# Fourteen unread band matmuls beside the row normalization of chain 0

### Which function is being tuned?

```python
# x: (32, 128, 256)
x = x + tanh(g_xattn[0]) * cross_attention(_layernorm(x), ctx_1024, ctx_1024, ...)  # |i - j| <= 64
h = _layernorm(x, axis=-1, eps=1e-05)        # the row normalization of the change
for c in range(6):                           # the graph of nodes
    q = ew[c, 0] * (nodes[in_q] @ We[eq] + be[eq])
    k = ew[c, 1] * (nodes[in_k] @ We[ek] + be[ek])
    v = ew[c, 2] * (nodes[in_v] @ We[ev] + be[ev])
    nodes[c] = act_w[c] * mha(q, k, v, Wq[c], Wk[c], Wv[c], Wo[c]) + q
x = x + tanh(g_ffn[0]) * layernorm(nodes[5], ln_g, ln_b)
```

### Which lines change?

Two steps of a new kind, `fill`, enter TensorE's list in every turn: eight matmuls between `cross_out/01` and `T4/10`, and six between `T4/10` and `turn/01`. Each multiplies the band by the identity (128x512) into `ps_out`, with a start and a stop of its own. They wait until the mix of chain 0 in the cross stage has been read out of that bank; the next mix, `M/10`, starts the bank anew. The second hunk of the diff only shifts the places of the weight preparation in the first turn by the two new steps.

```diff
-        S1/10 cross_out/01 T4/10 turn/01 T5/10 S0/10 T6/10 k/01 T7/10 qh/01 T0/10 T1/10 T2/10 S0/01 T3/10 M/10 T0/01
+        S1/10 cross_out/01 F8/10 T4/10 F6/10 turn/01 T5/10 S0/10 T6/10 k/01 T7/10 qh/01 T0/10 T1/10 T2/10 S0/01 T3/10 M/10 T0/01
...
-        0 0 3 8 13 16 16 18 18 18 19 19 45 45 46 46 62 64 64 64 64 64 77 77 87 87 88 88 99 99 111 111 112 112 112
-        114
+        0 0 3 8 13 16 16 18 18 18 19 19 47 47 48 48 64 66 66 66 66 66 79 79 89 89 90 90 101 101 113 113 114 114 114
+        116
...
+                elif st.kind == "fill":
+                    had = Step("mix", 1 - z, st.stage, 0, st.job)
+                    need(*at("out_taken", had._replace(kind="out_rest")))
+                    for n in range(st.part):
+                        nc.tensor.matmul(ps_out[:], ident_r[:], band_r[:].rearrange("p h k -> p (h k)"),
+                                         start=True, stop=True)
```

More of the change, by code:

```diff
@@ L57 @@
 STAGES = 1 + NODES
-NAMES = {"S": "scores", "X": "soft", "D": "scale", "T": "turn_p", "M": "mix", "R": "out_rest"}
+NAMES = {"S": "scores", "X": "soft", "D": "scale", "T": "turn_p", "M": "mix", "R": "out_rest",
+         "F": "fill"}
 ORDERS = {
     "pe": """
-        S1/10 cross_out/01 T4/10 turn/01 T5/10 S0/10 T6/10 k/01 T7/10 qh/01 T0/10 T1/10 T2/10 S0/01 T3/10 M/10 T0/01
+        S1/10 cross_out/01 F8/10 T4/10 F6/10 turn/01 T5/10 S0/10 T6/10 k/01 T7/10 qh/01 T0/10 T1/10 T2/10 S0/01 T3/10 M/10 T0/01
         cross_out/11 v/01 T1/01 k/02 T2/01 turn/11 T3/01 qh/11 k/11 M/01 S0/11 edge/02 node_out/02 k/12 T0/11 qh/02
```

### What does the profiler show before the change?

The page is one execution under the profiler, slowest core; times in us unless marked ns, Lnnn a source line. Parts: engine busy times, 40 slices in busy tenths (PEclk is TensorE's granted clock), DMA queues, the critical chain, the costliest instruction groups (busy, mean ns, idle before and its releaser), DMA issues.

```text
span 1651.0 us, 44941 instructions
## 1 busy us (share of the span) xinstructions
PE 1490.9 (90%) x17376; PEld 1347.5 (82%) x17376; DVE 1126.9 (68%) x2598; ACT 1092.9 (66%) x4968; POOL 665.7 (40%) x647
## 2 busy tenths in 40 slices
PE   5899999799988999889997999889998999979996
PEld 4688888689877898789986898768987889868985
DVE  5665667766677676766676666776677766776664
ACT  3666677567765676666776677657776677766774
POOL 2332244434453344533444334443445334353333
PEclk9999999999999999999998999999999999999998
DMA  6423433034311423123321343213341233212310
GB/s 186 166 72 141 140 117 108 22 103 129 120 58 56 128 79 122 52 82 106 116 85 39 97 138 93 85 46 106 102 135 52 59 116 112 82 40 91 108 60 14
DMA packets 54851, 155.49 MB, mean 94 GB/s; under 512 B 6384, under 2 KB 15216, under 8 KB 54640
## 3 DMA queue, kind: packets, MB, share of 16 engines
q1 hardware_dynamic: 54640, 152.63, 29.0%
HBM read 132.68 MB, written 19.92 MB: 92 GB/s over the span
## 4 chain that ended last, share of the span: by engine, by line
PE 73%; DVE 11%; ACT 9%; issue 4%; POOL 2%; DMA 0%; SPq 0%; POOLq 0%; ACTq 0%; DVEq 0%
PE ps_proj L883 21%; PE ps_turn L1048 12%; PE ps_proj L889 10%; PE ps_score L1038 9%; PE ps_out L1065 7%; PE ps_proj L898 6%; ACT probs L703 5%; DVE neg_max L852 3%; PE ps_proj L903 3%; DVE probs_t L864 3%; PE ps_score L1028 2%; PE ps_proj L913 2%; DVE normed_x L828 1%; ACT qh_t L657 1%; ACT node_t L657 1%
## 5 line engine op out<-in xcount | busy, mean ns | idle before, releaser
L622 POOL TENSOR_TENSOR probs<-probs,inv_sum 128x512 f32<-128x512 f32 x512 | 531.9, 1041 | 928.2 <-DVE inv_sum L857 927.8
L703 ACT ACTIVATE probs<-ps_score,neg_max 128x128 f32<-128x128 f32 x2048 | 723.4, 397 | 246.5 <-DVE neg_max L852 244.8
L703 ACT ACTIVATION_READ_ACCUMULATOR probs<-ps_score,neg_max 128x1 f32 x2048 | 487.1, 238 | 0.0
L864 DVE COPY probs_t<-ps_turn 128x512 f32<-128x512 f32 x512 | 349.5, 683 | 177.4 <-PE ps_turn L1048 176.1
L852 DVE TENSOR_REDUCE neg_max<-ps_score 128x4 f32<-128x512 f32 x512 | 337.1, 679 | 97.7 <-PE ps_score L1038 97.1
L1048 PE MATMUL ps_turn<-ident,probs 128*128 128x128 f32 x2048 | 325.1, 282 | 73.1 <-POOL probs L622 36.2
L1048 PEld LDWEIGHTS ps_turn<-ident,probs 128*128 128x128 f32 x2048 | 231.1, 143 | 115.7 <-POOL probs L622 92.3
L883 PE MATMUL ps_proj<-node_t,w_in 128*128 128x256 f32 x1536 | 227.8, 290 | 19.7 <-ACT node_t L657 15.6
L883 PEld LDWEIGHTS ps_proj<-node_t,w_in 128*128 128x128 f32 x1536 | 195.9, 189 | 32.2 <-issue 22.1
L1038 PEld LDWEIGHTS ps_score<-k_t,qh_t 32*128 32x128 f32 x4096 | 133.0, 195 | 39.2 <-issue 39.2
L1038 PE MATMUL ps_score<-k_t,qh_t 32*128 32x128 f32 x4096 | 157.2, 292 | 6.8 <-ACT qh_t L657 6.7
(11 more groups left out here) (110 smaller groups left out, 1868.1 us busy)
## 6 DMA issues: line engine op xcount, KB each, us to landing
w_in<-w_in_dram SPq DMA_DIRECT2D x126, 512.0 KB, 3.8
w_out<-w_out_dram SPq DMA_DIRECT2D x84, 512.0 KB, 4.2
w_in_dram<-w_in SPq DMA_DIRECT2D x18, 512.0 KB, 4.6
w_out_dram<-w_out SPq DMA_DIRECT2D x12, 512.0 KB, 4.7
ctx_t<-ctx_t_dram SPq DMA_DIRECT2D x16, 256.0 KB, 4.4
x_in<-x_dram SPq DMA_DIRECT2D x16, 256.0 KB, 2.9
out_dram<-result SPq DMA_DIRECT2D x16, 256.0 KB, 2.2
probs_t<-we_t_dram SPq DMA_DIRECT2D x13, 256.0 KB, 4.8
```

What stands on the lines that cost most here:

```text
L622: nc.gpsimd.tensor_tensor(p, p, bcast(inv_sum[:, u % 4, :], G, SEQ), ALU.mult).then_inc(signal["scaled"], 1)
L703: last = nc.scalar.activation(probs[:, u % PROBS, i, :], ps_score[j][:, i * SEQ:(i + 1) * SEQ], ACT.Exp, bias=neg_max[:, u % 4, i:i + 1], ...
L864: nc.vector.tensor_copy(probs_t[z][:, st.part].rearrange("p i q -> p (i q)"), ps_turn[number(st) % TURN_BANKS][:]).then_inc(signal["pt_rea ...
```

### How fast was the old version?

| what | value |
|---|---|
| median of 3 runs | 1651.18 us |
| profiled execution: its time, its span | 1653.04 us, 1651.0 us |
| mean granted TensorE clock | 0.978 of full speed |
| TensorE matmul busy | 1490.9 us, 90% |
| VectorE busy | 1126.9 us, 68% |
| ScalarE busy | 1092.9 us, 66% |
| GpSimd busy | 665.7 us, 40% |
| chain that ended last, share of TensorE | 73% |

### Faster or slower?

New time over old: 0.9948, so faster.

The changed kernel takes 1645.0 us (median of 6 runs, 1640.88 to 1648.05), the kernel before 1652.47 us beside it (6 runs, 1649.4 to 1654.19). The ratio is 0.9948, with a 95% interval of 0.9936 to 0.996: faster by half a per cent, about 7.5 us, where 16 us were forecast. The profiled execution took 1645.15 us; its span is 1643.1 us (1651.0 before) and its mean granted clock 0.985 (0.978 before).

A forecast was written before the change was run, and what follows sets the result against it. The prediction took the chain of waits through TensorE's slow work after the row normalization to set the end. From 1651 us it took 19 us of savings less 3 us for two falls, giving 1635 us, range 1630 to 1643 us.

The forecast's parts named there:

- The step that was right: Beside the row normalization: fourteen unread matmuls fit TensorE's idle stretches of 2.20 and 1.69 us, so row transposes start at full clock.
- The saving per turn: From the row transposes to the transpose behind the scores, 5.62 us before: about 2.5 us less, 1.4 us in the first turn.
- The step that failed: In the gaps between transposes behind the scores: the clock falls a second time in two turns, giving back 3 us.
- The sum: Whole kernel: seven times 2.5 and 1.4 are 19 us, 3 us come back, and 1651 less 16 is 1635 us.
- The rivals: At the fills: unread matmuls run at half speed, row transposes start some 1.5 us later per turn, about 1663 us; slower: 0.03.

### Why the prediction missed by half

**The step that was right.** The prediction held that TensorE's two idle stretches beside the row normalization drop its clock to the lower level, that this slow work lies on the path that sets the end, and that fourteen unread matmuls keep the clock up and delay nothing. The trace after shows each part: the granted clock is 1.00 there in all turns, the row transposes and the two steps behind them take 3.29 us where they took 5.62, and the row transposes still wait 0.29 us for VectorE, so the fills ended early enough. The saving per turn was put at 2.5 us; it is 2.33 us on that stretch, since the row transposes and the transpose behind them shrank to 1.08 us and not to 0.9. From turn to turn it is 2.2 us in the mean (194.0 to 194.4 us before without a second fall, 192.0 to 192.1 us after without one), and 1.8 us from the row transposes of the eighth turn to the end, so 2.6 us less over seven turns than forecast. The Trainium skill, "TensorE: Matmul & The Clock Gate", section "What's actually happening", says that activity is what releases the throttle, with 1.2 and 2.4 GHz as the two levels; the trace agrees, with 2.05 us for the four band matmuls at the lower level and 1.17 us at the upper.

**The step that failed.** The prediction allowed for falls behind the scores, where TensorE waits for VectorE's copies between transposes (the second gap, from `T0/10` to `M/10`), as two falls of 1.5 us, 3 us in all. The profiled execution shows four falls of 2.3 to 2.5 us, 9.7 us in all, in the fourth to seventh turn. This is the main cause of the missing gain: with eight more unread matmuls in that second gap the kernel took 1637.5 us, a ratio of 0.9903 to the kernel before against 0.9948 without them, and not one fall was left there. So both the number and the size were too small. The size was taken from the one such fall of the kernel before, which began 6.9 us after the clock had come back from the fall ahead of it. That fall lasted 3.4 us (898.5 to 901.9 us); after the change the falls last 6.8 us, through the scores, a transpose and most of the mix, which takes 3.64 us instead of 1.95. Why they last longer is not shown. The sum also took both falls off in full, though the 1651 us that it starts from already holds one of them: that is 1.5 us in the other direction.

**Why four turns.** The number was a guess from one turn in eight. The steps alone do not decide it: the steps of the gap and TensorE's busy time in it (2.25 us of 4) are the same in the third turn, which keeps a clock of 1.00, and in the fourth, which falls to 0.51. In the four turns that fall, the clock drops 4.0 to 4.2 us after `T0/10`, and the drops are 194.5 to 194.6 us apart. A turn with a fall takes 194.4 to 194.5 us, nearly that distance, so the next one stood almost alike; a turn without one takes 192.0 us. That this kept the falls going is argued, and why the eighth turn has none is not shown. With 0.9 us of work added to each turn, far from both gaps, the falls of the second gap stood in the fourth and the eighth turn. In that profiled execution the clock also fell at 49 us, ahead of the first added matmul, where the changed kernel ran the same steps at 1.00. The Trainium skill, "TensorE: Matmul & The Clock Gate", section "What's actually happening", says that the watch on TensorE's activity runs freely and does not restart with the kernel; falls that differ at the same steps agree with that. So four is the count of one execution. One fall of 6.8 us at half clock takes about 0.002 off the mean clock of a run (an estimate from 6.8 and 1643 us), and the six runs have mean clocks of 0.984 to 0.989, about two such falls more or fewer.

**The sum as it came out.** In the profiled executions: 13.1 us for six turns (2.2 us each), 1.8 us from the eighth turn's row transposes to the end, 1.2 us for the first turn, 1.5 us for the second fall of the kernel before, which is gone from its old place, less 9.7 us: 7.9 us. The terms are read from the starts of the row transposes, so they add up to the difference of the spans (1651.0 and 1643.1) by construction; the medians differ by 7.5 us.

**The rivals.** That the unread matmuls do not hold the clock, or run at half speed and push the row transposes back by 1.5 us a turn, did not happen: the eight took 2.00 us and the six 1.64 us. That the later falls answer to the added work is excluded by the run with both gaps filled, which has 64 more added matmuls and no fall in the second gap. That the fills push later work back is excluded as well: turns without a fall take 192.1 us there, against 192.0 us. With the second gap alone filled the kernel took 1651.45 us against 1653.27, and the falls at the row normalization were there in all eight turns: the later gap mattered only once the earlier one was closed.

**What stays open.** At a third place, from `T0/00` to `M/00`, transposes of chain 0 wait for VectorE. It had one fall after the change, three with both gaps filled and five in the kernel with 0.9 us added to each turn, at 1.1 to 1.4 us each where a turn shows it. Filling it was not tried, nor was a third bank or copy that might remove VectorE's waits. Why only one turn of eight fell in the second gap before the change, and four after it, is not shown either.

### What carries over to other kernels?

When matmuls that nothing reads are to keep TensorE's clock up, list every stretch of a turn in which it is partly idle, not only the one in which the clock falls now: here the next one took back 9.7 us of a gain of about 17.6, and the two fills together brought 15.8 us where each alone brought 7.5 and 1.8. Do not count the falls to come from one short example: here one of 3.4 us became four of 6.8 us. In a loop they can repeat from turn to turn, as they did in four turns here, or skip turns, as they did with 0.9 us added to each turn. Compare the time of a turn with and without a fall; that gives the price of one directly.

### What did the runs show of the hardware?

- The falls of the changed kernel came with no idle time longer than 0.88 us just ahead of them: three transposes of 0.6 us, the second and third behind a wait of that length. No single long gap came before them.
- The same steps with the same busy time fell in one turn and not in the next, and in one profiled execution and not in another. Six executions of the changed kernel spread from 1640.88 to 1648.05 us (mean clocks of 0.988 and 0.984), four of the kernel with both gaps filled from 1636.64 to 1638.98 us.
- Four band matmuls of 512 columns cost 0.9 us per turn ahead of a mix (192.97 against 192.05 us), less than the 1.1 us expected of them. In the trace the mix starts 1.03 us after the first of them (372.19 and 373.22 us), 0.26 us each, and about 0.1 us of that was idle time before.
